# Attention scores from two float32r parts of q and k instead of three bf16 parts

## The edit

q and k are split into two float32r parts. ScalarE writes the first part, VectorE the rest, which is the second part as it stands. The stack has four products (64 rows) and one row of zeros, written once, and is float32r; SyncE fills it with eight transfers. The ScalarE cast and the GpSimd subtraction are gone. Some tiles share memory in another way to make room.

```diff
-TERMS = [(0, 0), (0, 1), (1, 0), (1, 1), (0, 2), (2, 0)]
-KROWS = len(TERMS) * HD
+TERMS = [(0, 0), (0, 1), (1, 0), (1, 1)]
+KROWS = len(TERMS) * HD + 1
...
+        stack_all = asb("stack_all", [P, 2, 2, H, T], F32R)
+        stack = [stack_all[0:KROWS, i, :, :, :] for i in range(2)]
...
+        qk_part = [asb(f"qk_part{i}", [P, 2, 2, T], F32R) for i in range(2)]
...
+            pad = stack_all[KROWS - 1:KROWS, :, :, :, :].rearrange("o i s h (j p) -> o (i s h j) p", p=P).bitcast(F32)
+            sp.dma_start(pad, zeros[0:1, :].unsqueeze(1).broadcast_to([1, 4 * H * T // P, P])).then_inc(
+                S["stack_pad"], 16)
...
-                    sp.wait_ge(S["split_pool"], b.n + 1)
+                    sp.wait_ge(S["rest_done"], b.n + 1)
...
-                            sp.dma_start(stack[b.par][i * HD:(i + 1) * HD, side, :, :],
-                                         qk_part[b.par][:, side, part, :]).then_inc(stacked[b.par], 16)
+                            sp.dma_start(stack[b.par][i * HD:(i + 1) * HD, side, :, :].bitcast(F32),
+                                         qk_part[b.par][:, side, part, :].bitcast(F32)).then_inc(stacked[b.par], 16)
...
-                    g.wait_ge(S["part2_done"], b.n + 1)
-                    part = qk_part[b.par]
-                    g.tensor_tensor(part[:, :, 2, :], qk_rest[b.par][:, :, :], part[:, :, 1, :],
-                                    ALU.subtract).then_inc(S["split_pool"], 1)
...
-                    act.wait_ge(S["rest_done"], b.n + 1)
-                    act.copy(qk_part[b.par][:, :, 1, :], qk_rest[b.par][:, :, :]).then_inc(S["part2_done"], 1)
...
-                    v.tensor_tensor(qk_rest[b.par][:, :, :], qk_ps.rearrange("p (s t) -> p s t", s=2),
-                                    qk_part[b.par][:, :, 0, :], ALU.subtract).then_inc(S["rest_done"], 1)
+                    v.tensor_tensor(qk_part[b.par][:, :, 1, :], qk_ps.rearrange("p (s t) -> p s t", s=2),
+                                    qk_part[b.par][:, :, 0, :].bitcast(F32), ALU.subtract).then_inc(S["rest_done"], 1)
```

More of the change, by code:

```diff
@@ L28 @@
 F32 = mybir.dt.float32
+F32R = mybir.dt.float32r
 BF16 = mybir.dt.bfloat16
@@ L139, in tower_kernel, with asb @@
         earlier = sb("earlier", [P, P], BF16)
-        minus_sel = sb("minus_sel", [P, H, P], BF16)
+        attention = ctx.enter_context(ExitStack())
+        def asb(name, shape, dt=F32):
+            return attention.enter_context(nc.sbuf_tensor(name, shape, dt))
+        minus_sel = asb("minus_sel", [P, H, P], BF16)
+        stack_all = asb("stack_all", [P, 2, 2, H, T], F32R)
+        stack = [stack_all[0:KROWS, i, :, :, :] for i in range(2)]
+        bias = asb("bias", [P, H, BIASW])
+        bias_flat = bias[:, :, :].rearrange("p h u -> p (h u)")
+        qk_part = [asb(f"qk_part{i}", [P, 2, 2, T], F32R) for i in range(2)]
+        attention.close()
+        arena = sb("arena", [P, E * F])
+        gates = sb("gates", [P, TILES, E])
+        plan_i = sb("plan_i", [1, 4 * P], I32)
+        gap_exp = sb("gap_exp", [P, TILES])
+        gap_exp1 = sb("gap_exp1", [P, TILES])
+        share = sb("share", [P, TOP_K, TILES])
+        after_attention = sb("after_attention", [P, 55296 // 4 - E * F - TILES * E - 4 * P - (2 + TOP_K) * TILES])
         group_mask = sb("group_mask", [P, P])
@@ L155, in tower_kernel @@
         bias_t = sb("bias_t", [NREL, H])
-        conv_wide = sb("conv_wide", [P, CONTEXT, P])
         wqkT = sb("wqkT", [P, 2, P])
@@ L160, in tower_kernel @@
         embT = sb("embT", [P, VOCAB])
-        convT = sb("convT", [P, CONTEXT, P])
         table = sb("table", [P, 3, CONTEXT, D], BF16)
[L164 to L175, removed]
         w2_in_quads = arena[:, :].rearrange("p (a f) -> p a f", a=E)
@@ L189, in tower_kernel @@
         xnT = [sb(f"xnT{i}", [P, T]) for i in range(2)]
-        qk_part = [sb(f"qk_part{i}", [P, 2, 3, T], BF16) for i in range(2)]
         v_op = [sb(f"v_op{i}", [P, NT, H, VW]) for i in range(4)]
         scored = sb("scored", [P, 2, H, NT * T])
+        conv_wide = scored[:, 0, 0, :].rearrange("p (k c) -> p k c", k=4)[:, 0:CONTEXT, :]
+        convT = scored[:, 0, 1, :].rearrange("p (k c) -> p k c", k=4)[:, 0:CONTEXT, :]
+        table_rest = scored[:, 0, 2, :].rearrange("p (k c) -> p k c", k=4)[:, 0:CONTEXT, :]
+        bias_ext = scored[0:H, 0, 3, :]
         row_max = [sb(f"row_max{i}", [P, NT, H]) for i in range(2)]
@@ L241, in tower_kernel @@
         plan_f = sb("plan_f", [P, 4])
[L242 to L245, removed]
         gates_k = arena[:, E * F - TOP_K * TILES * E:E * F].rearrange("p (k t e) -> p k t e", k=TOP_K, e=E)
-        gates = sb("gates", [P, TILES, E])
         gateT_all = probs[:, 3:5, :].rearrange("p a (g t) -> p (a g) t", t=P)
@@ L279, in tower_kernel @@
         onehot_done embed_mm relu_done stat_dve rstd_pool xn_done xnT_mm xnT_done w1_mm w1_done qk_mm
-        part1_done rest_done split_pool part2_done v_mm v_done scores_mm scored_dve max_split minus_max_done
+        part1_done rest_done stack_pad v_mm v_done scores_mm scored_dve max_split minus_max_done
         centered max_mm maxT_done turned_mm exp_done val_mm oT_done o_mm o_chain o_norm_done hres_done
@@ L292, in tower_kernel @@
         STAT, LN2, RSTD2, ROUTE, COUNT, SLOT = 4, 4, 2, 8, 2, 4
+        STACKED = 32 * len(TERMS)
         SP, PE, DVE = mybir.EngineType.SP, mybir.EngineType.PE, mybir.EngineType.DVE
@@ L644, in _ @@
             sp.dma_start(emb_nat[:, :], emb).then_inc(S["weights_in"], 16)
+            sp.wait_ge(S["const_dve"], 1)
+            pad = stack_all[KROWS - 1:KROWS, :, :, :, :].rearrange("o i s h (j p) -> o (i s h j) p", p=P).bitcast(F32)
+            sp.dma_start(pad, zeros[0:1, :].unsqueeze(1).broadcast_to([1, 4 * H * T // P, P])).then_inc(
+                S["stack_pad"], 16)
             def shift_bias():
                 sp.wait_ge(S["bias_row"], 3)
-                sp.dma_start(bias_rows[:, :], bias_ext[:, :]).then_inc(S["bias_in"], 16)
+                sp.dma_start(bias_rows[:, :], bias_ext).then_inc(S["bias_in"], 16)
                 sp.wait_ge(S["bias_in"], 16)
@@ L761, in step @@
                         S["rstd_pool"], 1)
-                b = at(3)
-                if b.live:
-                    g.wait_ge(S["part2_done"], b.n + 1)
-                    part = qk_part[b.par]
-                    g.tensor_tensor(part[:, :, 2, :], qk_rest[b.par][:, :, :], part[:, :, 1, :],
-                                    ALU.subtract).then_inc(S["split_pool"], 1)
                 b = at(-2)
@@ L1132, in score @@
                         if h == 0:
-                            pe.wait_ge(stacked[b.par], 32 * len(TERMS) * b.half + 32 * len(TERMS))
+                            pe.wait_ge(stacked[b.par], STACKED * b.half + STACKED)
                         wait(pe, S["scored_dve"], NT * (H * b.n + h - 1))
@@ L1183, in step @@
                     pe.wait_ge(S["bias_done"], 6)
+                    pe.wait_ge(S["stack_pad"], 16)
                 score(0)
```

## The computation

```python
h = relu(conv(emb[x]))                                  # x: 32 x 256 tokens, D = 128
q, k, v = heads(layernorm(h) @ Wq.T), ...               # 8 heads of 16
scores = einsum('bhid,bhjd->bhij', q, k) * 16**-0.5 + bias[rel]
h = h + einsum('bhij,bhjd->bhid', softmax(scores), v)
z = layernorm(h)
top_vals, top_idx = top_k(z @ gate_w.T, 2)
h_mean[e] = mean over the tokens of e of silu(z @ w1[e].T)
out = h + sum_k softmax(top_vals)[k] * (h_mean @ w2)[top_idx[k]]
```

## The kernel as it stood

| | before |
|---|---|
| time, median of 3 runs | 717.76 us (717.23 to 718.12) |
| span of the profiled execution | 717.1 us |
| TensorE busy, products / weight loads | 606.2 us (85%) / 403.7 us (56%) |
| VectorE busy | 526.4 us (73%) |
| ScalarE busy | 469.8 us (66%) |
| GpSimd busy | 296.0 us (41%) |
| score products (line 1139) | 512, 101.3 us |
| scores plus bias, row maximum (line 975) | 512, 202.8 us |
| GpSimd's part of the split (line 767) | 32, 37.2 us |

### Profiler output for the unedited kernel

The page is one execution under the profiler, slowest core; times in us unless marked ns, Lnnn a source line. Parts: engine busy times, 40 slices in busy tenths (PEclk is TensorE's granted clock), DMA queues, the critical chain, the costliest instruction groups (busy, mean ns, idle before and its releaser), DMA issues.

```text
span 717.1 us, 18308 instructions
## 1 busy us (share of the span) xinstructions
PE 606.2 (85%) x4522; PEld 403.7 (56%) x4523; DVE 526.4 (73%) x2379; ACT 469.8 (66%) x1107; POOL 296.0 (41%) x508
## 2 busy tenths in 40 slices
PE   3879988888887888888778888899629999999947
PEld 2647766565675666667556666666414444444423
DVE  4367887877886886887688887888485777777775
ACT  1338877766775866677676777678816777777700
POOL 4222355554554545455455555555647730000000
PEclk9989999999998999999999999999958999999979
DMA  2443343232433233233223333231036642222108
GB/s 56 144 110 87 77 104 100 77 95 66 100 95 84 79 83 94 74 94 98 72 76 92 92 92 84 66 82 45 30 102 167 164 113 67 68 67 69 33 1 234
DMA packets 109138, 63.37 MB, mean 88 GB/s; under 512 B 14326, under 2 KB 105987, under 8 KB 109083
## 3 DMA queue, kind: packets, MB, share of 16 engines
q1 hardware_dynamic: 100594, 49.61, 27.0%
q0 software_dynamic: 6176, 12.66, 6.0%
q10 hardware_dynamic: 2313, 0.53, 0.4%
HBM read 23.87 MB, written 13.71 MB: 52 GB/s over the span
## 4 chain that ended last, share of the span: by engine, by line
PE 47%; DVE 21%; issue 15%; POOL 10%; DMA 2%; ACT 2%; DVEq 1%; ACTq 1%; SPq 0%; POOLq 0%
PE ps_score L598 9%; PE ps_turn L598 9%; POOL expert_rows L749 5%; DVE scored L975 5%; PE ps_turn L1153 5%; PE ps_score L1139 5%; PE ps_val L1176 4%; PE bank_b L1245 4%; POOL rstd L760 3%; PE bank_a L1201 2%; DVE xn L1043 2%; DVE largest_at L345 1%; DVE row_max L975 1%; DMA bias_t<-in_L_attn_rel_pos_bias 1%; DVE o_norm L1059 1%
## 5 line engine op out<-in xcount | busy, mean ns | idle before, releaser
L975 DVE CUSTOM_DVE_ANT_0 scored<-ps_score,arena 128x256 f32<-128x256 f32 x512 | 202.8, 414 | 39.2 <-PE ps_score L1139 21.0
L832 ACT ACTIVATE probs<-ps_turn 128x512 f32<-128x512 f32 x256 | 152.5, 601 | 94.7 <-PE ps_turn L1153 76.1
L749 POOL DMA_INDIRECT expert_rows<-xn,slot_i x128 | 127.6, 997 | 100.6 <-DVE slot_i L397 69.6
L1153 PE MATMUL ps_turn<-ident,scored 128*128 128x128 f32 x1024 | 157.8, 277 | 0.7 <-ACT probs L832 0.6
L1139 PE MATMUL ps_score<-arena 96*128 96x256 bf16 x512 | 101.3, 280 | 46.4 <-DVE row_max L975 40.7
L533 DVE TENSOR_TENSOR scored<-scored,probs 128x512 f32 x144 | 99.7, 692 | 44.8 <-ACT probs L450 44.6
L1153 PEld LDWEIGHTS ps_turn<-ident,scored 128*128 128x128 f32 x1024 | 121.1, 143 | 7.9 <-ACT probs L832 1.4
L824 ACT ACTIVATE scored<-scored,minus_max 128x256 f32<-128x256 f32 x256 | 115.4, 504 | 0.0
L1139 PEld LDWEIGHTS ps_score<-arena 96*128 96x128 bf16 x512 | 38.5, 99 | 80.2 <-DVE row_max L975 58.6
L598 PE MATMUL ps_score<-w1T,probs 128*128 x144 | 73.8, 608 | 0.2 <-issue 0.2
L598 PE MATMUL ps_turn<-w1T,probs 128*128 x144 | 72.6, 600 | 0.0
(11 more groups left out here) (219 smaller groups left out, 996.3 us busy)
## 6 DMA issues: line engine op xcount, KB each, us to landing
arena<-qk_part SPq DMA_DIRECT2D x384, 64.0 KB
probs<-expert_rows SPq DMA_DIRECT2D x72, 64.0 KB, 1.8
xnT<-expert_rows SPq DMA_DIRECT2D x72, 64.0 KB, 1.8
tok<-in_x SPq DMA_DIRECT2D x32, 128.0 KB
w_in<-in_L_ffn_w SPq DMA_DIRECT2D x32, 128.0 KB, 3.5
arena<-in_L_ffn_w POOLq DMA_DIRECT2D x64, 64.0 KB, 2.2
out<-hres SPq DMA_DIRECT2D x16, 256.0 KB, 2.7
expert_rows<-xn,slot_i POOLq DMA_INDIRECT x128
```

The source lines that it names most:

```text
L749: g.indirect_dma_start(expert_rows[0:ZERO_ROW, :], bass.IndirectOffsetOnAxis(slot_i[b.par][:, c:c + 1], 0), xn2[b.par][:, t, :], None).the ...
L832: act.activation(probs[:, h, :], ps_turn[h % 2][:, :], ACT.Exp).then_inc(S["exp_done"], 1)
L975: v.tensor_tensor_reduce(scored[:, b.par, h, t * T:(t + 1) * T], ps_score[h % 2][:, t * T:(t + 1) * T], bias[:, h, u:u + T], 1.0, LOW, ALU ...
L1153: mm = pe.matmul(bank[:, j * T + t * P:j * T + (t + 1) * P], scored[:, b.par, h, t * T + j * P:t * T + (j + 1) * P], ident[:, :], start=(j ...
```

## Forecast, written ahead of the run

No engine was taken as full in the attention loop; VectorE was nearly gapless, its `chosen` comparison on the path. 717.8 - 8 (comparisons) + 2 (float32r score products) gives 712 us, 0.8% less; range 702 to 731 us.

## Timing with the edit

Run time stayed within half a per cent, up by 0.34%.

The kernel after takes 719.94 us (median), the kernel before, run beside it, 717.70 us: a ratio of 1.0034, with a 95% interval of 1.0025 to 1.0042. It is slower by a third of a per cent, where 0.8% less had been forecast.

What follows compares the result with a forecast made beforehand.

Steps and rivals of the forecast that it cites:

- Most comes back, say 8 us: VectorE's `chosen` comparison beside the GpSimd subtraction in the attention loop: 64 comparisons x 150 ns is 9.6 us, about 8 regained.
- About 2 us lost: 512 score products on TensorE in float32r: stream as in bf16, longer weight loads hide behind products, about 2 us lost.
- The rival: Score products: float32r streams like one record of a float32 product, 421 ns; 19 us lost, about 729 us; slower 0.28.
- The stack's transfers ... have about a step of slack: SyncE's stack transfers per attention step, twelve of 64 KB becoming eight of 128 KB: about a step of slack.
- VectorE is nearly gapless ... but for its wait for the GpSimd rstd: VectorE in an attention step: nearly gapless except waiting for rstd before xn, 21.9 us over the 280 us stretch.

## Looking back

### Why the prediction was wrong

The forecast was 712 us, 8 us gained on VectorE less 2 us lost on score products; the time rose from 717.70 to 719.94 us. **The main cause is a collision the forecast did not look for.** VectorE waits when its loop returns, every fourth step (we read this as the fetch of the loop's code), and just then the float32r transfers to the stack (the copy of q's and k's parts that TensorE reads for the scores) hold the DMA engines. Its wait there grew from about 3.1 to about 5.5 us, and the four steps across a return from 71.6 to 83.3 us in sum. With nothing changed but the moment of those transfers in one step of four, past the return, the same kernel takes 706.30 us: 13.6 us less than after, 1.5% less than before.

- *"Most comes back, say 8 us", from the comparisons beside the GpSimd subtraction.* Right. The comparisons fell from 335 to 185 ns on average, from 20.7 to 11.9 us in sum over the whole span, and the ordinary step from 14.70 to 14.31 us, 7.3 us over nineteen such steps. With a subtraction that nobody needs put back on GpSimd the kernel took 740.10 us and the comparisons up to 1.27 us, and in its trace, as in the one before, every comparison that was held up ends within 0.06 us of the end of a subtraction. The Trainium skill, "SBUF — State Buffer", section "SBUF: two separate sides", says that VectorE and GpSimd share a pair of ports, held for a whole instruction, and that a VectorE operation with two SBUF inputs is shut out while a GpSimd one reads SBUF. The trace agrees: the comparison, the mask and the running count, all with two inputs, took up to 1.18, 0.97 and 1.05 us before, and none of them over 0.2 us after. The normalization to xn was held up in the same way too, twice, for up to 1.17 us; its inputs are one tensor and two columns, a case that this sentence does not name.
- *"About 2 us lost" on float32r products.* Rather less. Loads went from 99 to 193 ns and records of products from 281 to 332 ns, but with the same two parts in bf16 an ordinary step takes 14.32 us, and in float32r 14.31. TensorE waits there for VectorE either way (23.5 and 21.0 us in 280 us).
- *The rival: products at the pace of a float32 pass, 729 us.* It did not happen; the time rose for another reason.
- *"The stack's transfers ... have about a step of slack".* This step failed. It is true of the stack's own deadline: TensorE waited 2.0 us for it in all. But it asked only who waits for these transfers, not what else needs the DMA engines, and so put their cost at nothing. Eight transfers of 128 KB, issued 0.64 us apart, left packets of 158 ns in place of 27, and the queue's share of the engines went from 27.0 to 57.1%. The 8 KB instruction packet at the return began 2.3 us into VectorE's wait in place of 1.0 and took 1.2 us in place of 0.5. The waits themselves make up 9.8 of the 11.8 us that the four return steps grew by; behind them TensorE's clock also stayed longer at its lower level, 1.2 GHz, and what that took was not measured apart.
- *"VectorE is nearly gapless ... but for its wait for the GpSimd rstd", 21.9 us in 280 us.* This reading was wrong, and it hid the place. In the same stretch of the trace before VectorE is idle 25.4 us before the score additions, 13.2 of them with no releaser, and these are the four returns:

```profile
L975 DVE CUSTOM_DVE_ANT_0 scored<-ps_score,arena 128x256 f32<-128x256 f32 x289 | 115.5, 414 | 25.4 <-issue 13.2 <-PE ps_score L1139 9.0
```

That the wait is for code is read from that packet, which starts at nearly the same distance into every such wait of a kernel, and from the run that moved only the transfers; the fetch was not measured by itself. That the transfers lengthen the wait is shown by that run. The Trainium skill, "Runtime: NRT & Kernel Launch", section "Instruction fetch mechanics", says that a taken branch to code outside the engine's instruction memory forces a DMA fetch before execution goes on. The traces are in line with it, with 3.1 us at such a return even before the change.

That less traffic alone would mend it was wrong too: with half of the transfers, the queue's share at 32.3%, the wait was still 5.1 us, because those left were in flight at the return. With the same bytes in rows of 512 it was 3.4 us.

### What to carry to other kernels

A transfer that nothing waits for may still cost time: ask what else needs the DMA engines while it runs. At the return of a loop that is, as these traces are read, the code of the loop. Look for long "issue" pieces in the chain of waits at the line of the loop statement, and keep bursts of transfers away from that moment. An instruction that is off the path can likewise hold up another engine while it runs, as the GpSimd subtraction did with VectorE's operations of two inputs.

### What the hardware showed unexpectedly

- Packets of 1,024 bytes from SBUF to SBUF, in transfers of 128 KB issued every 0.64 us, take 158 ns in the median, though the first 128 of each batch take 46 ns; the same bytes as 512-byte packets, 64 KB at a time, take 27 ns each. Another order of the destinations brought 126 ns.
- Twice the weight load (193 ns against 99) on 512 products was invisible in an ordinary step.
- At the return of VectorE's loop it executed nothing for 2.7 to 3.1 us even when no packet of the stack was under way.
- Moving one batch of transfers in four by a few microseconds was worth 1.9% of the kernel's time (706.30 against 719.94 us).
